# Distance attention on one core: weights read in place from a padded tile, linear term as eight matmuls

## The chip, the cores and the metric

One core of a Trainium2 chip runs the whole program. The metric is the device time of one execution in microseconds. The kernel before took 714.06 us in the median of three runs (710.6, 714.06, 715.25). The profile is one execution, taken by the hardware profiler.

## The reference

Input x is 16 rows of 256 tokens by 64 channels. A depthwise convolution (5 taps, stride 2) leaves 128 tokens, followed by a normalisation over a whole row, an affine map and a PReLU. Then comes `h + attention(layernorm(h))` with 8 heads, and after it a mixture of six small experts with top 2 routing. What matters here are the attention's logits, which are distances and not products:

```
k = x[:, :, None, :] * wk[None, None]                 # 64 channels, 8 heads
score[s, t, h] = -sum_w |q[b,s,h,w] - k[b,t,h,w]| / sqrt(64)
a = softmax over s, with one more logit of zero; a is used transposed and as it is, with two sets of values
```

## The kernel before, in words

The sixteen rows go in eight groups of two (`NG`, `BG`). With |z| = 2 relu(z) - z the distance splits in a sum of relus and a linear term. For each group and each of 16 steps (`NHALF`, in the code "half"), VectorE and ScalarE write relu(q/wk - x) of two tokens for each of four 32-token blocks into one half of the tile `D` (`relu_piece`, L386 on VectorE and L385 on ScalarE: five and three pieces of 128x1024). TensorE then sums them over the channels with 32 matmuls (`distances`, L1013, a matmul of f32 shows as two records): eight heads by four blocks of 32 output tokens, accumulated in PSUM banks 0 to 3 (`R`). A matmul's weight is 128x32, zero but in two columns which hold |wk| of the head; which two is set by the step. These windows are cut out of `hot` (8 heads by 62 columns, |wk| in column 30 for the upper 64 partitions and 31 for the lower) by GpSimd, which copies one window for all heads before each half (`windows`, L305) into the half of `window` that is free. `half_free`, `dve_half`, `act_half` and `win_ready` tie the engines together; D and window have two halves.

The linear term opens R. TensorE multiplies the group's transposed x with `sum_wq` (`sum_opening`, L996, one f32 matmul; the rows of its result are sums over the channels of q with sign, at rows 0, 64 and 96). ScalarE rounds it to bf16 (`first_opening`, L454), VectorE forms the remainder (`subtract_first`, L704, two instructions), GpSimd the remainder of that (`split_opening`, L298), and eight bf16 matmuls with the rows of `head_row` (`start_distances`, L1003) spread it over all tokens of the group.

Attention on a group: `project_q` of the next group (L989, eight f32 matmuls of 64 rows, which VectorE saves at L686), exponentials on ScalarE (L463), the values' matmuls (L1033, L1036), VectorE's normalisation (L721), transposes (L1048), `A` times `V` (L1063), and after them `start_distances` of the next group and its first halves. GpSimd's `copy_x` (L337, L339) fetches x of this and the next group into fixed tiles.

Group 0 is written out, groups 1 to 6 are a loop on every engine (with an inner loop over eight steps of two halves), and group 7 is written out. In group 0 VectorE also normalises the rows of the other groups between its pieces, and GpSimd adds the residual (`residual`, L289 and L291) and takes roots (L280); in group 7 the second half of the network begins. The order of work on each engine is the order in the code.

Of the kernel before, what the change touches and what calls it, by code (L numbers as in the profile page):

```python
# [61 lines left out]
def build(nc, x_t, cols, cols2, rows, out):  # L62
    with ExitStack() as ctx:
# [34 lines left out]
        sum_wq = sb("sum_wq", [P, P])  # L98
        sum_bq = sb("sum_bq", [P, P])
        sum_b = sb("sum_b", [P, 1])  # L100
        sum_q = sb("sum_q", [P, 4])
        half_sgn = sb("half_sgn", [P, 4, C])
        rest = sb("rest", [P, GC])
        bv_parts = ctx.enter_context(nc.sbuf_tensor("bv_parts", [P, 2 * NH * C], BF16))
        bv_rest = sb("bv_rest", [P, 2 * NH * C])
        opening = ctx.enter_context(nc.sbuf_tensor("opening", [P, GC], BF16))
        head_row = ctx.enter_context(nc.sbuf_tensor("head_row", [P, NH, P], BF16))
        hot = sb("hot", [P, NH, 62])
        window = sb("window", [P, 2, NH, 32])
# [95 lines left out]
        x_copied = sem("x_copied")  # L205
        qp_ready = sem("qp_ready")
        q_ready = sem("q_ready")
        sums_ready = sem("sums_ready")
        sum_b_psum, sum_b_ready = sem("sum_b_psum"), sem("sum_b_ready")
        rows_ready = sem("rows_ready")  # L210
        qsum_psum = sem("qsum_psum")
        first_part = sem("first_part")
        rest_ready = sem("rest_ready")
        opening_ready = sem("opening_ready")
# [4 lines left out]
        win_ready = sem("win_ready")  # L219
# [47 lines left out]
        def _(pool):  # L267
# [26 lines left out]
            def split_opening(G):  # L294

                pool.wait_ge(win_ready, G * NHALF + 2)
                pool.wait_ge(rest_ready, G + 1)
                nc.gpsimd.tensor_tensor(opening[96:P, :], rest[96:P, :], opening[96:P, :],  # L298
                                        ALU.subtract).then_inc(opening_ready, 1)

            def windows(G, J, halves=(0, 1)):
                for half in halves:

                    pool.wait_ge(half_free, G * NHALF + J * 2 + (half + 1))
                    nc.gpsimd.tensor_copy(window[:, half, :, :],  # L305
                                          hot[:, :, bass.ds(J * -4 + (30 - 2 * half), 32)]).then_inc(win_ready, 1)

            step(nc.gpsimd.memset(ones[:], 1.0))
            step(nc.gpsimd.memset(minus_half[:], -0.5))
            nc.gpsimd.memset(head_row[:], 0.0).then_inc(rows_ready, 1)  # L310
# [3 lines left out]
            step(nc.gpsimd.tensor_copy(hot[0:C, :, 30], abs_wk[0:C, :]))  # L314
            step(nc.gpsimd.tensor_copy(hot[C:P, :, 31], abs_wk[C:P, :]))
            windows(0, 0)
            pool.wait_ge(win_ready, 2)
# [11 lines left out]
            split_opening(0)  # L329
            pool.wait_ge(opening_ready, 1)  # L330
# [20 lines left out]

            def between(G, last=False):

                copy_x(G + 1, last)


                for half in range(2):
                    nc.gpsimd.tensor_copy(window[:, half, :, :],
                                          hot[:, :, 30 - 2 * half:62 - 2 * half]).then_inc(win_ready, 1)
                split_opening(G + 1)  # L360

            between(0)
# [4 lines left out]
            with pool.Fori(1, STEPS) as J:  # L367
                windows(NG - 2, J)
            between(NG - 2, True)
            pool.wait_ge(const2_loaded, 16)  # L370
            pool.wait_ge(opening_ready, NG)
            nc.gpsimd.tensor_copy(pick_b[:], cst("pick")).then_inc(pick_ready, 1)
            for k in range(2, NHALF):
                windows(NG - 1, k // 2, (k % 2,))
                if k == 9:
                    root(0, 3)
            root(1, 3)
# [11 lines left out]
        def _(act):  # L389
# [61 lines left out]
            def first_opening(G, bank):  # L451

                act.wait_ge(qsum_psum, G + 1)
                nc.scalar.activation(opening[:], ps[:, bank, 0:GC], ACT.Identity, bias=sum_b[:]).then_inc(first_part, 1)  # L454

            def attention(G, last=False):
# [13 lines left out]
                if not last:  # L470
                    first_opening(G + 1, 0)
# [9 lines left out]
            for at in PART_ROWS:  # L481
                nc.scalar.activation(head_row[at:at + 32, :, :],
                                     ident[at:at + 32, at:at + NH].unsqueeze(2).to_broadcast([32, NH, P]),
                                     ACT.Copy).then_inc(rows_ready, 1)
# [8 lines left out]
            act.wait_ge(sum_b_ready, 1)  # L493
            first_opening(0, 3)
# [74 lines left out]
        def _(dve):  # L569
# [130 lines left out]
            def subtract_first(G, bank):  # L700

                dve.wait_ge(first_part, G + 1)
                for to in (rest, opening):
                    ins = nc.vector.scalar_tensor_tensor(out=to[64:P, :], in0=ps[64:P, bank, 0:GC],  # L704
                                                         scalar=sum_b[64:P, :], in1=opening[64:P, :], op0=ALU.add,
                                                         op1=ALU.subtract)
                ins.then_inc(rest_ready, 1)

            def attention(G, last):
# [123 lines left out]
            step(nc.vector.memset(sum_wq[:], 0.0))  # L833
            step(nc.vector.memset(sum_bq[:], 0.0))
            step(nc.vector.tensor_tensor(sum_bq[:, 0:NH], sgn_wk[:], cst("bq"), ALU.mult))
            step(nc.vector.tensor_scalar(sum_bq[:, 0:NH], sum_bq[:, 0:NH], -0.5, None, ALU.mult))
# [6 lines left out]
            for at in PART_ROWS:  # L843
                for i in range(2):
                    rows_i = slice(C * i, C * i + C)
                    ins = nc.vector.tensor_copy(sum_wq[rows_i, at + 4 * i:at + 4 * i + 4], sum_q[rows_i, :])
                if at:
                    ins = nc.vector.tensor_copy(sum_bq[:, at:at + NH], sum_bq[:, 0:NH])
            ins.then_inc(sums_ready, 1)
# [6 lines left out]
            dve.wait_ge(sum_b_psum, 1)  # L856
            nc.vector.tensor_copy(sum_b[:], ps[:, 3, GC:GC + 1]).then_inc(sum_b_ready, 1)
# [12 lines left out]
            dve.wait_ge(sum_b_ready, 1)  # L870
            subtract_first(0, 3)
# [71 lines left out]
        def _(pe):  # L943
# [31 lines left out]
            def weigh_x(n):  # L975

                pe.wait_ge(xt_ready[n], (1, XT_BANKS)[n])
                for b in range(size(EARLY[n])):
                    ins = nc.tensor.matmul(ps[:, 4, b * NH:(b + 1) * NH], XT[0:C, EARLY[n].start + b, :], wk8[0:C, :],
                                           start=(b == 0), stop=True, skip_group_check=True)  # L980
# [13 lines left out]
            def sum_opening(x, bank):  # L994

                nc.tensor.matmul(ps[:, bank, 0:GC], sum_wq[:], x, start=True, stop=True,  # L996
                                 skip_group_check=True).then_inc(qsum_psum, 1)
# [21 lines left out]
            def attention(G, last):  # L1019
                pe.wait_ge(x_copied, G + 1)  # L1020
                pe.wait_ge(o_saved, G + 1)
                if not last:
                    project_q(x_next)
                    pe.wait_ge(e_ready, G * BANKS + 1)
                    sum_opening(x_next[:], 0)
                for b in range(BG):
# [4 lines left out]
                    for half in range(2):  # L1031
                        rows = slice(C * half, C * half + C)
                        nc.tensor.matmul(ps[:, 4 + 2 * b + half, :], head_row[:, 0, :],  # L1033
# [101 lines left out]
            def third_layer(u):  # L1135
# [6 lines left out]
                for g in range(GH):  # L1142
# [16 lines left out]
            pe.wait_ge(sums_ready, 1)  # L1159
            nc.tensor.matmul(ps[:, 3, GC:GC + 1], sum_bq[0:C, :], ones[0:C, 0:1], start=True, stop=True,  # L1160
                             skip_group_check=True).then_inc(sum_b_psum, 1)
# [5 lines left out]
            pe.wait_ge(sum_b_ready, 1)  # L1167
# [127 lines left out]
```

## Time and profile before

| | |
|---|---|
| median of three runs | 714.06 us |
| the three runs | 710.6, 714.06, 715.25 us |
| span of the profiled execution | 713.4 us (no other time of that execution is given) |
| TensorE busy | 655.8 us (92%) |
| VectorE, ScalarE, GpSimd busy | 585.6, 520.0, 106.0 us |
| one looped group | 75.5 us |

Times in the views count from the first instruction of the profiled execution. Busy shares tell how full an engine is, not whether the end waits for it; that is read from the chain of waits. PE is TensorE, PEld its weight loads, DVE VectorE, ACT ScalarE, POOL GpSimd; a q behind the name is the engine's own sequencer.

### The profile page before, as it was taken

What the parts mean: (1) busy time and instruction counts of PE and PEld (TensorE: products, weight loads), DVE (VectorE), ACT (ScalarE), POOL (GpSimd) and SP (SyncE); (2) the same over time, 40 slices, a digit from 0 to 9 for tenths busy, and PEclk for the clock granted to TensorE, in tenths of its full rate; (3) what the DMA queues carried; (4) which work ended last, traced back from release to release, by engine and by line L of the source; (5) the groups of instructions that cost most, each with busy time, mean ns of one, the idle gap of its engine ahead of it and who ended that gap; (6) DMA issues with size and microseconds to landing.
All of it is one profiled execution on the core that took longest, in us unless ns stands there. A gap on an engine that the chain in (4) does not pass through costs nothing.

```text
span 713.4 us, 23098 instructions
## 1 busy us (share of the span) xinstructions
PE 655.8 (92%) x9502; PEld 425.1 (60%) x9502; DVE 585.6 (82%) x931; ACT 520.0 (73%) x746; POOL 106.0 (15%) x172
## 2 busy tenths in 40 slices
PE   5698889999999999999999999999999999899997
PEld 5455555666566665666566656665666656554654
DVE  5899985899689979899699969996999699996342
ACT  4277753888678868888688858886788678876542
POOL 3322530111021101110101011100201021210000
PEclk9689998999999999999999999999999999999999
DMA  6000000000000000000000000000000000000001
GB/s 252 1 2 2 2 1 1 2 0 0 0 1 0 0 0 0 0 0 0 0 0 0 0 0 0 0 0 0 0 0 0 0 1 2 2 2 2 1 0 31
DMA packets 3407, 5.45 MB, mean 8 GB/s; under 512 B 2224, under 2 KB 2608, under 8 KB 3248
## 3 DMA queue, kind: packets, MB, share of 16 engines
q1 hardware_dynamic: 2944, 3.42, 1.4%
q10 hardware_dynamic: 432, 1.59, 0.6%
q8 instruction: 23, 0.38, 0.2%
q14 instruction: 8, 0.07, 0.0%
HBM read 4.49 MB, written 0.52 MB: 7 GB/s over the span
## 4 chain that ended last, share of the span: by engine, by line
PE 49%; DVE 32%; ACT 8%; issue 7%; DVEq 2%; DMA 1%; POOL 1%; ACTq 0%; SPq 0%; POOLq 0%
PE ps L1013 34%; DVE D L386 25%; ACT A L463 5%; PE ps L1063 3%; DVE A L721 2%; DVEq L386 2%; PE ps L1132 2%; ACT D L385 2%; PE ps L1143 1%; PE ps L1120 1%; DVE V L726 1%; DMA xc<-x_t 1%; PE ps L955 1%; PE ps L1003 1%; PE ps L989 1%
## 5 line engine op out<-in xcount | busy, mean ns | idle before, releaser
L1013 PE MATMUL ps<-D,window 128*32 128x256 f32 x8192 | 461.2, 382 | 35.4 <-DVE D L386 23.3
L386 DVE TENSOR_SCALAR D<-qn,neg_x 128x1024 f32<-128x1024 f32 x640 | 453.1, 779 | 32.3 <-PE ps L1013 31.9
L385 ACT ACTIVATE D<-qn,neg_x 128x1024 f32<-128x1024 f32 x384 | 412.6, 1145 | 69.6 <-PE ps L1013 60.7
L1013 PEld LDWEIGHTS ps<-D,window 128*32 128x32 f32 x8192 | 300.2, 110 | 193.2 <-issue 74.8
L305 POOL COPY window<-hot 128x256 f32 (+1 forms) x114 | 56.1, 492 | 396.5 <-PE ps L1013 396.4
L463 ACT ACTIVATE A<-ps,neg_xw 128x128 f32<-128x128 f32 x128 | 44.9, 402 | 31.2 <-PE ps L1013 31.2
L686 DVE TENSOR_SCALAR qn<-ps,const,inv_wk 128x256 f32<-128x256 f32 x64 | 29.8, 538 | 31.5 <-PE ps L989 31.5
L1036 PE MATMUL ps<-const,x_now 64*128 64x512 f32 x64 | 36.0, 642 | 0.0
L463 ACT ACTIVATION_READ_ACCUMULATOR A<-ps,neg_xw 128x1 f32 x128 | 31.0, 242 | 0.0
L469 ACT ACTIVATE V<-ps 128x1024 f32<-128x1024 f32 x8 | 8.3, 1038 | 25.7 <-PE ps L1036 25.7
L809 DVE TENSOR_TENSOR D<-D,ps 128x512 f32<-128x512 f32 x12 | 8.2, 687 | 21.8 <-ACT D L546 21.8
L1063 PE MATMUL ps<-AT,V 128*64 128x128 f32 x256 | 25.5, 276 | 0.2 <-ACT AT L474 0.2
L1063 PE MATMUL ps<-A,V 128*64 128x128 f32 x256 | 25.1, 273 | 0.0
L337 POOL COPY x_now<-XT 128x256 f32 (+1 forms) x8 | 6.1, 756 | 115.5 <-PE ps L1036 114.8
L721 DVE TENSOR_TENSOR A<-A,rden 128x512 f32<-128x512 f32 x32 | 21.8, 723 | 0.3
L1048 PEld LDWEIGHTS ps<-const,A 128*128 128x128 f32 x128 | 13.7, 141 | 9.9 <-DVE A L721 5.0
L1048 PE MATMUL ps<-const,A 128*128 128x128 f32 x128 | 17.5, 280 | 1.9 <-DVE A L721 1.1
L474 ACT ACTIVATE AT<-ps 128x512 f32<-128x512 f32 x32 | 16.7, 613 | 2.3 <-PE ps L1048 2.3
L280 POOL TENSOR_TENSOR small<-small,minus_half 128x2 f32<-128x2 f32 (+1 forms) x6 | 11.9, 1984 | 40.9 <-DVE small L655 33.1
L1033 PEld LDWEIGHTS ps<-bv_parts,head_row 128*128 128x128 bf16 x32 | 3.1, 97 | 24.2 <-issue 18.6
L1063 PEld LDWEIGHTS ps<-AT,V 128*64 128x64 f32 x256 | 15.9, 137 | 1.7 <-issue 1.7
L1063 PEld LDWEIGHTS ps<-A,V 128*64 128x64 f32 x256 | 16.4, 137 | 0.0
(150 smaller groups left out, 359.8 us busy)
## 6 DMA issues: line engine op xcount, KB each, us to landing
const<-cols SPq DMA_DIRECT2D x1, 1708.5 KB, 12.2
const<-cols ACTq DMA_DIRECT2D x1, 640.0 KB, 7.1
xc<-x_t SPq DMA_DIRECT2D x1, 520.0 KB, 8.9
row<-rows ACTq DMA_DIRECT2D x1, 512.0 KB, 8.3
out<-D SPq DMA_DIRECT2D x2, 256.0 KB, 2.6
row<-rows ACTq DMA_DIRECT2D x1, 405.0 KB, 4.8
xc<-x_t SPq DMA_DIRECT2D x2, 130.0 KB, 7.3
xc<-x_t SPq DMA_DIRECT2D x1, 260.0 KB, 8.4
```

What stands on the lines that cost most here:

```text
L305: nc.gpsimd.tensor_copy(window[:, half, :, :], hot[:, :, bass.ds(J * -4 + (30 - 2 * half), 32)]).then_inc(win_ready, 1)
L385: return nc.scalar.activation(dst, qn[:, :, b, :], ACT.Relu, bias=minus_x)
L386: return nc.vector.tensor_scalar(dst, qn[:, :, b, :], minus_x, 0.0, ALU.add, ALU.max)
L463: e = nc.scalar.activation(A[:, hd, b, :], R[:, hd, b * T:(b + 1) * T], ACT.Exp, scale=-0.25, bias=flat(neg_xw[:])[:, bass.ds(G * (BG * NH ...
L474: nc.scalar.activation(AT[:, 2 * k:2 * k + 2, :, :], ps[:, AT_BANK + k, :].rearrange("p (h b t) -> p h b t", h=2, b=BG), ACT.Copy).then_in ...
L686: ins = nc.vector.tensor_scalar(qn[:, hd, :, :], ps[:, 4 + 2 * turn + bank, k * GC:(k + 1) * GC].rearrange("p (b t) -> p b t", b=BG), cst( ...
L721: nc.vector.tensor_tensor(A[:, hs, :, :], A[:, hs, :, :], rden[:, hs, :].unsqueeze(3).to_broadcast([P, HEADS_PER_BANK, BG, T]), ALU.mult). ...
L1013: ins = nc.tensor.matmul(R[32 * g:32 * g + 32, hd, :], window[:, half, hd, :], D[:, half, g, hd * GC:(hd + 1) * GC], start=False, stop=Fal ...
L1036: ins = nc.tensor.matmul(ps[:, 4 + 2 * b + half, :], x_now[rows, b, :], wv[rows, :], start=False, stop=True, skip_group_check=True)
L1048: ins = nc.tensor.transpose(ps[:, AT_BANK + k, n * T:(n + 1) * T], A[:, 2 * k + n // 2, n % 2, :], ident)
L1063: ins = nc.tensor.matmul(ps[C * b:C * b + C, 6, 0:T], V[:, b, d, hd * C:(hd + 1) * C], (AT, A)[d][:, hd, b, :], start=(hd == 0 and d == 0) ...
L1132: nc.tensor.matmul(ps[:, 2 + u % 2, :], cst("w2")[:, e * P:(e + 1) * P], H1[:, u % 2, :], start=True, stop=True).then_inc(h2_psum, 1)
```

## The change

`window`, its copies and `win_ready` go; `distances` reads its weights from `hot`, at an offset that must be a constant, so TensorE's inner loop is written out eightfold. The split opening goes with `sum_wq`, `sum_b`, `rest`, `opening` and `head_row`. In its place stand eight f32 matmuls: `lin_w` holds the summed weights of each head repeated in 128 columns, for heads 0 to 3 on the upper 64 partitions and 4 to 7 on the lower ones, and x streams past. The bias's part goes into `weigh_x` (one matmul more), which feeds the exponentials' bias. GpSimd's `copy_x` now waits for the linear part.

```
             sum_q = sb("sum_q", [P, 4])
+            lin_w = sb("lin_w", [P, 4, P])
+            sum_bq = sb("sum_bq", [P, NH])
+        part_rows = ctx.enter_context(nc.sbuf_tensor("part_rows", [P, P], BF16))
-        window = sb("window", [P, 2, NH, 32])
...
 GpSimd
-            windows(0, 0)
...
-            split_opening(0)
...
             def copy_x(G, last):
                 pool.wait_ge(vp_ready, G * BG + BG)
-                pool.wait_ge(qsum_psum, G + 1)
+                pool.wait_ge(lin_psum, G + 1)
...
-            for k in range(2, NHALF):
-                windows(0, k // 2, (k % 2,))
-                if k == 9:
-                    root(1, 2)
-                if k in (12, 14):
-                    residual((k - 12) // 2)
+            root(1, 2)
+            for part in range(2):
+                residual(part)
...
-            with pool.Fori(1, NG - 2) as G:
-                with pool.Fori(1, STEPS) as J:
-                    windows(G, J)
-                between(G)
+            with pool.Fori(2, NG - 1) as G:
+                copy_x(G, False)
...
 ScalarE, in attention
-                if not last:
-                    first_opening(G + 1, 0)
 VectorE, in attention
-                    subtract_first(G + 1, 0)
...
 VectorE, at the start (eight small copies into sum_wq and sum_bq before)
+            nc.vector.tensor_copy(lin_w[:], sum_q[:].unsqueeze(2).to_broadcast([P, 4, P])).then_inc(sums_ready, 1)
...
 TensorE
             def weigh_x(n):
...
+                ins = nc.tensor.matmul(ps[:, 4, 0:size(EARLY[n]) * NH], ones[0:C, :],
+                                       sum_bq[0:C, :].unsqueeze(1).to_broadcast([C, size(EARLY[n]), NH]),
+                                       start=False, stop=True, skip_group_check=True)
...
-            def start_distances(G):
-                pe.wait_ge(opening_ready, G + 1)
-                for hd in range(NH):
-                    nc.tensor.matmul(R[:, hd, :], head_row[:, hd, :], opening[:],
-                                     start=(hd % HEADS_PER_BANK == 0), stop=False, skip_group_check=True)
+            def linear_part(x):
+                for m in range(4):
+                    for i in range(2):
+                        rows = slice(C * i, C * i + C)
+                        ins = nc.tensor.matmul(R[:, 4 * i + m, :], lin_w[rows, m, :], x[rows, :, :],
+                                               start=(m % HEADS_PER_BANK == 0), stop=False, skip_group_check=True)
+                ins.then_inc(lin_psum, 1)
             def distances(G, J, halves=(0, 1)):
                 for half in halves:
-                    pe.wait_ge(win_ready, G * NHALF + J * 2 + (half + 1))
                     pe.wait_ge(dve_half, G * NHALF + J * 2 + (half + 1))
                     pe.wait_ge(act_half, G * NHALF + J * 2 + (half + 1))
+                    at = 30 - 2 * (2 * J + half)
...
-                            ins = nc.tensor.matmul(R[32 * g:32 * g + 32, hd, :], window[:, half, hd, :],
+                            ins = nc.tensor.matmul(R[32 * g:32 * g + 32, hd, :], hot[:, hd, at:at + 32],
...
 TensorE, in attention
-                    sum_opening(x_next[:], 0)
...
-                    start_distances(G + 1)
+                    linear_part(x_next)
...
             with pe.Fori(1, NG - 1) as G:
-                with pe.Fori(0, STEPS) as J:
+                for J in range(STEPS):
                     distances(G, J)
                 attention(G, False)
```

## Rows read from the trace of the kernel before

**Rows 1.** The page, busy us of each engine (share of the span).
```profile
PE 655.8 (92%) x9502; PEld 425.1 (60%) x9502; DVE 585.6 (82%) x931; ACT 520.0 (73%) x746; POOL 106.0 (15%) x172
```
**Rows 2.** Chain of waits in a looped group: start us, us, what.
```profile
304.86 3.69 PE ps L1013 x64
...
309.59 2.74 DVE D L386 x4
312.42 3.69 PE ps L1013 x64
```
**Rows 3.** Timeline of one period: start us, us, engine line op [idle before].
```profile
312.42 7.11 PE L1013 MATMUL ps<-D,window 128*32 128x256 f32 x128 [0.45 <-DVE D L386]
316.28 0.40 POOL L305 COPY window<-hot 128x256 f32 x1 [3.70 <-PE ps L1013]
316.33 4.51 ACT L385 ACTIVATE D<-qn,neg_x 128x1024 f32<-128x1024 f32 x4 [0.97 <-PE ps L1013]
316.35 0.88 DVE L386 TENSOR_SCALAR D<-qn,neg_x 128x1024 f32<-128x1024 f32 x1 [0.58 <-PE ps L1013]
```
**Rows 4.** L1013 in the looped groups (busy, mean ns, idle); L386's min/median/max ns.
```profile
L1013 PE MATMUL ps<-D,window 128*32 128x256 f32 x6144 | 341.5, 380 | 18.8 <-DVE D L386 18.8
...
L386 DVE TENSOR_SCALAR D<-qn,neg_x x640: 733/743/2864, 32.6 to 646.2; 128x1024 f32<-128x1024 f32 x160
```
**Rows 5.** Timeline and chain of the first group; last, GpSimd's second addition.
```profile
42.15 0.90 DVE L386 TENSOR_SCALAR D<-qn,neg_x 128x1024 f32<-128x1024 f32 x1 [0.57 <-PE ps L1013]
84.98 3.67 DVE L386 TENSOR_SCALAR D<-qn,neg_x 128x1024 f32<-128x1024 f32 x2
85.29 2.82 POOL L289 TENSOR_TENSOR base<-h,xn2x 128x1024 f32<-128x1024 f32 x1
88.17 0.74 POOL L305 COPY window<-hot 128x256 f32<-128x256 f32 x1
90.88 5.35 PE ps L1013 x64
L291 POOL TENSOR_TENSOR base<-base,row x1: 2820/2820/2820, 96.7 to 96.7; 128x1024 f32<-128x1024 f32 x1
```
**Rows 6.** Durations of L721 and L989's loads (ns); timeline of one attention part.
```profile
L721 DVE TENSOR_TENSOR A<-A,rden x32: 681/686/885, 120.2 to 662.1; 128x512 f32<-128x512 f32 x32
L989 PEld LDWEIGHTS ps<-x_next,const x112: 182/187/334, 113.8 to 570.1; 64*128 64x128 f32 x112
266.62 2.00 PE L989 MATMUL ps<-x_next,const 64*128 64x256 f32 x16
281.19 1.05 PE L1003 MATMUL ps<-opening,head_row 128*128 128x256 bf16 x8
282.16 4.31 PE L1013 MATMUL ps<-D,window 128*32 128x256 f32 x76
```
**Rows 7.** Timeline of the start.
```profile
23.22 0.81 PE L996 MATMUL ps<-XT,sum_wq 128*128 128x256 f32 x2 [0.47 <-ACT XT L408]
23.96 2.08 PE L989 MATMUL ps<-XT,const 64*128 64x256 f32 x8
32.86 1.86 PE L1003 MATMUL ps<-opening,head_row 128*128 128x256 bf16 x8 [0.53 <-DVE small L617]
109.75 3.73 PE L979 MATMUL ps<-wk,XT 64*128 64x8 f32 x28
```
**Rows 8.** Busy us (count) and DMA by stretch (36:131, 206.7:584); branch; landing.
```profile
206.63:282.16 75.53, 71.73 (x1143) 46.66 (x1142) 65.16 (x99) 60.49 (x87) 9.14 (x19) 1.00 0.00 0
q8 instruction: 9, 0.15, 0.6%
DMA packets 0, 0.00 MB, mean 0 GB/s; under 512 B 0, under 2 KB 0, under 8 KB 0
L1188 PEldq COMPARE_BRANCH x6: 67/209/233, 205.0 to 582.6; - x6
out<-D SPq DMA_DIRECT2D x2, 256.0 KB, 2.6
```

More of the change, by code:

```diff
@@ L205, in build @@
         x_copied = sem("x_copied")
+        lin_psum = sem("lin_psum")
         qp_ready = sem("qp_ready")
@@ L218, in build @@
         bv_ready = sem("bv_ready")
-        win_ready = sem("win_ready")
+        hot_ready = sem("hot_ready")
         dve_half, act_half = sem("dve_half"), sem("act_half")
@@ L292, in residual @@
                                             ALU.add).then_inc(base_ready, 1)
[L294 to L306, printed above, removed]
             step(nc.gpsimd.memset(ones[:], 1.0))
             step(nc.gpsimd.memset(minus_half[:], -0.5))
-            nc.gpsimd.memset(head_row[:], 0.0).then_inc(rows_ready, 1)
+            nc.gpsimd.memset(part_rows[:], 0.0).then_inc(rows_ready, 1)
             pool.wait_ge(rows_ready, 1)
@@ L313, in _ @@
             pool.wait_ge(wk_ready, 1)
-            step(nc.gpsimd.tensor_copy(hot[0:C, :, 30], abs_wk[0:C, :]))
-            step(nc.gpsimd.tensor_copy(hot[C:P, :, 31], abs_wk[C:P, :]))
-            windows(0, 0)
-            pool.wait_ge(win_ready, 2)
+            nc.gpsimd.tensor_copy(hot[0:C, :, 30], abs_wk[0:C, :]).then_inc(hot_ready, 1)
+            nc.gpsimd.tensor_copy(hot[C:P, :, 31], abs_wk[C:P, :]).then_inc(hot_ready, 1)
             pool.wait_ge(bv_first, 1)
@@ L328, in _ @@
             pool.wait_ge(bv_ready, 1)
-            split_opening(0)
-            pool.wait_ge(opening_ready, 1)
             root(1, 1)
@@ L350, in _ @@
             copy_x(0, False)
[L352 to L362, printed above, removed]
-            with pool.Fori(1, NG - 2) as G:
-                with pool.Fori(1, STEPS) as J:
-                    windows(G, J)
-                between(G)
-            with pool.Fori(1, STEPS) as J:
-                windows(NG - 2, J)
-            between(NG - 2, True)
+            copy_x(1, False)
+            with pool.Fori(2, NG - 1) as G:
+                copy_x(G, False)
+            copy_x(NG - 1, True)
             pool.wait_ge(const2_loaded, 16)
-            pool.wait_ge(opening_ready, NG)
+            pool.wait_ge(x_copied, NG)
             nc.gpsimd.tensor_copy(pick_b[:], cst("pick")).then_inc(pick_ready, 1)
[L373 to L377, printed above, removed]
+            for n in range(2):
+                root(n, 3)
         def relu_piece(engine, G, J, half, g, b):
@@ L449, in pieces @@
                     piece.then_inc(act_half, 1)
-            def first_opening(G, bank):
-                act.wait_ge(qsum_psum, G + 1)
-                nc.scalar.activation(opening[:], ps[:, bank, 0:GC], ACT.Identity, bias=sum_b[:]).then_inc(first_part, 1)
             def attention(G, last=False):
@@ L481, in _ @@
             for at in PART_ROWS:
-                nc.scalar.activation(head_row[at:at + 32, :, :],
-                                     ident[at:at + 32, at:at + NH].unsqueeze(2).to_broadcast([32, NH, P]),
+                nc.scalar.activation(part_rows[at:at + 32, :], ident[at:at + 32, at:at + 1].to_broadcast([32, P]),
                                      ACT.Copy).then_inc(rows_ready, 1)
@@ L492, in _ @@
             save_xt(0, (0,))
-            act.wait_ge(sum_b_ready, 1)
-            first_opening(0, 3)
             square(1, 1)
@@ L698, in pieces @@
                     piece.then_inc(dve_half, 1)
[L700 to L707, printed above, removed]
             def attention(G, last):
@@ L830, in _ @@
             nc.vector.tensor_scalar(wk8[:], abs_wk[:], -0.125, None, ALU.mult).then_inc(wk_ready, 1)
[L833 to L836, printed above, removed]
+            step(nc.vector.tensor_tensor(sum_bq[:], sgn_wk[:], cst("bq"), ALU.mult))
+            step(nc.vector.tensor_scalar(sum_bq[:], sum_bq[:], 0.125, None, ALU.mult))
             dve.wait_ge(qv_loaded, 16)
@@ L842, in _ @@
             step(nc.vector.tensor_reduce(sum_q[:], half_sgn[:], AX.X, ALU.add))
[L843 to L849, printed above, removed]
+            nc.vector.tensor_copy(lin_w[:], sum_q[:].unsqueeze(2).to_broadcast([P, 4, P])).then_inc(sums_ready, 1)
             dve.wait_ge(rows_loaded, 16)
@@ L869, in _ @@
             negate_x(0)
-            dve.wait_ge(sum_b_ready, 1)
-            subtract_first(0, 3)
             conv_centre(1)
@@ L978, in weigh_x @@
                 for b in range(size(EARLY[n])):
-                    ins = nc.tensor.matmul(ps[:, 4, b * NH:(b + 1) * NH], XT[0:C, EARLY[n].start + b, :], wk8[0:C, :],
-                                           start=(b == 0), stop=True, skip_group_check=True)
+                    nc.tensor.matmul(ps[:, 4, b * NH:(b + 1) * NH], XT[0:C, EARLY[n].start + b, :], wk8[0:C, :],
+                                     start=(b == 0), stop=False, skip_group_check=True)
+                ins = nc.tensor.matmul(ps[:, 4, 0:size(EARLY[n]) * NH], ones[0:C, :],
+                                       sum_bq[0:C, :].unsqueeze(1).to_broadcast([C, size(EARLY[n]), NH]),
+                                       start=False, stop=True, skip_group_check=True)
                 ins.then_inc(xw_psum[n], 1)
@@ L992, in project_q @@
                     ins.then_inc(qp_ready, 1)
-            def sum_opening(x, bank):
-                nc.tensor.matmul(ps[:, bank, 0:GC], sum_wq[:], x, start=True, stop=True,
-                                 skip_group_check=True).then_inc(qsum_psum, 1)
-            def start_distances(G):
-                pe.wait_ge(opening_ready, G + 1)
-                for hd in range(NH):
-                    nc.tensor.matmul(R[:, hd, :], head_row[:, hd, :], opening[:],
-                                     start=(hd % HEADS_PER_BANK == 0), stop=False, skip_group_check=True)
+            def linear_part(x):
[5 more added lines that the diff above has]
+                ins.then_inc(lin_psum, 1)
             def distances(G, J, halves=(0, 1)):
                 for half in halves:
-                    pe.wait_ge(win_ready, G * NHALF + J * 2 + (half + 1))
                     pe.wait_ge(dve_half, G * NHALF + J * 2 + (half + 1))
                     pe.wait_ge(act_half, G * NHALF + J * 2 + (half + 1))
+                    at = 30 - 2 * (2 * J + half)
                     for hd in range(NH):
                         for g in range(TQ):
-                            ins = nc.tensor.matmul(R[32 * g:32 * g + 32, hd, :], window[:, half, hd, :],
+                            ins = nc.tensor.matmul(R[32 * g:32 * g + 32, hd, :], hot[:, hd, at:at + 32],
                                                    D[:, half, g, hd * GC:(hd + 1) * GC],
@@ L1023, in attention @@
                     project_q(x_next)
-                    pe.wait_ge(e_ready, G * BANKS + 1)
-                    sum_opening(x_next[:], 0)
                 for b in range(BG):
@@ L1032, in attention @@
                         rows = slice(C * half, C * half + C)
-                        nc.tensor.matmul(ps[:, 4 + 2 * b + half, :], head_row[:, 0, :],
+                        nc.tensor.matmul(ps[:, 4 + 2 * b + half, :], part_rows[:],
                                          bv_parts[:, 512 * half:512 * half + 512], start=True, stop=False,
@@ L1157, in _ @@
             sum_tokens(0, 1)
-            pe.wait_ge(sums_ready, 1)
-            nc.tensor.matmul(ps[:, 3, GC:GC + 1], sum_bq[0:C, :], ones[0:C, 0:1], start=True, stop=True,
-                             skip_group_check=True).then_inc(sum_b_psum, 1)
             for g in range(3, NG):
@@ L1166, in _ @@
             pe.wait_ge(qv_loaded, 16)
-            pe.wait_ge(sum_b_ready, 1)
-            sum_opening(XT[:, 0:BG, :], 3)
             project_q(XT[:, 0:BG, :], (0,))
@@ L1175, in _ @@
             pe.wait_ge(rows_ready, 1 + PARTS)
+            pe.wait_ge(hot_ready, 2)
             pe.wait_ge(conv_saved, 1)
             pe.wait_ge(var_ready[1], 1)
-            start_distances(0)
+            pe.wait_ge(sums_ready, 1)
+            linear_part(XT[:, 0:BG, :])
             for k in range(NHALF):
```

13 lines of the change are left out of this document (removed).

## The prediction

> **What bounds the kernel now.** Four views, in this order. The page's busy shares [rows 1] show TensorE busy for 92% of the span and VectorE for 82%: neither is free, so I asked which wait ends last. The chain of waits in one of the six looped groups [rows 2] repeats every 7.56 us (304.86 to 312.42): 3.69 us of TensorE at L1013, VectorE's pieces at L386 (the last four of them are one row of 2.74 us). The timeline of one such period [rows 3] shows why. D has two halves. TensorE runs both (7.11 us), then sits idle 0.45 us; VectorE restarts as soon as the first half is released and hands it back after five pieces (0.8 for the first and 2.74: 3.53 us). So a period is one TensorE half (3.7) plus five pieces (3.53) plus hand-overs (0.3), and not twice the busier engine: 2 x 3.46 us for TensorE would be 6.9. ScalarE idles 0.97 us there against VectorE's 0.58: its three pieces don't decide. Between groups lies the attention part, 15 us of the 75.5 us of a group [rows 8], where the chain goes through ScalarE's exponentials, VectorE's multiplies at L721, then TensorE. The third view, the rows of single instructions, prices what is removed; the fourth, the DMA view, tells what the loop costs in code loading.
>
> **GpSimd's window copies go.** They never hold TensorE in the looped groups: no such wait stands there, 18.8 us of TensorE's idle time there is put down to VectorE [rows 4]. But each copy starts 0.07 us before a VectorE piece, and that piece takes 0.88 us [rows 3], where the median is 0.743 [rows 4]; with pieces pitched at 0.66 us, VectorE loses 0.145 us. One such loss in each period is on the cycle above: seven periods per group (the eighth ends in attention), six groups: 42 x 0.145 = 6.1 us. The other half's loss is off the cycle: that half starts when TensorE releases it, 0.2 us earlier than it would be needed. The new period is 7.42 us, still above TensorE's 6.9 and above what ScalarE needs. In the first group, unrolled and bound by VectorE (it also normalises the other fourteen rows), six pieces of about 0.9 us [one in rows 5] stand on the path: 0.9 us. In the last group some four: 0.5 us. Together 7.5 us. The Trainium skill ("SBUF — State Buffer", Who interferes with whom) says that the later of the two is fully blocked until the first one ends. By that rule a piece would lose the 0.33 us that are left of the copy, and 42 of them 14 us; the row has 0.145, so the sum goes by the row, and the larger price is a rival.
>
> **GpSimd's copies of x move.** They waited for the opening's matmul and V, now for the linear part, some 7 us later. In their old place the first of them slows the last multiply at L721 from 0.686 to 0.885 us [rows 6], on the chain in six attention parts: -6 x 0.2 = -1.2 us. In the new place they meet VectorE's pieces for the second half of the next group, which TensorE wants 3.5 us later: nothing; uncovered, they would cost 0.3 us a group. The cast of pick moves with them, into the last group's pieces, equally covered.
>
> **The split opening goes.** Per group: one f32 matmul at L996 (0.70 us), ScalarE's 0.47 us at L454, VectorE's two at L704 (about 0.9), GpSimd's 1.17 at L298. L996 lies in the shadow of the exponentials, where TensorE waits for VectorE anyway. The others lie beside TensorE's 64 matmul records at L1063 and only make the first pieces of the next group earlier, whose end (281.7 and 281.8) is 0.4 us ahead of TensorE already [rows 6]: 0. What is late next there is TensorE itself.
>
> **The linear part comes.** It stands where the eight bf16 matmuls at L1003 stood: from the last AV matmul straight into them and from them straight into L1013, no wait between. Those take 1.05 us, start to start 0.97 (281.19 to 282.16). Eight f32 matmuls of 64 rows by 256 columns, alternating between the two row halves and two banks, stand in the trace as project_q at L989: 2.00 us, 1.92 start to start by its sixteen records [rows 6]. So +0.94 us for each of seven transitions, +6.6 us. Bounds: 0 if the pieces of the next group were late anyway (they aren't), and twice 1.92 less 0.97 = 2.9 us a group if the row halves didn't overlap. The first group's linear part is covered: it starts when the variance row lets it, and the first pieces end 3.3 us later.
>
> **Start.** After the first transpose, L996 goes (23.22 to 23.96), and VectorE's pair at L704 too (24.89 to 25.8) [rows 7]. VectorE then waited until 26.6 for sum_tokens, which stands behind L996 on TensorE, so 0.74 us come free. Against it: TensorE runs there at the lower of its two clock levels (L989 2.08 us for half of what takes 2.00 later), so the linear part would be 3.6 us instead of L1003's 1.86 and end some 0.3 us behind the pieces: -0.5. The earlier DVE copies and memsets that go (some 1.2 us before 11.2 us) are covered by the convolution, which holds TensorE until 12.4. The bias in weigh_x: one more f32 matmul of 112 columns behind 28 records that take 3.73 us [rows 7], two records of 0.133 us, with VectorE waiting: +0.3.
>
> **GpSimd's other work moves up.** With no windows between them, both residual additions run back to back as soon as xn is there (85.1 us). Today the second stands at 96.7, where ScalarE and the transposes set the pace. The first blocks a piece for 2.86 us instead of 0.74 [rows 5]. A window copy issued at 88.17 got in ahead of the next piece, so the second addition will too, and there VectorE is the bound: the chain goes through the blocked pieces to L1013 at 90.88. +2.1 us. Bounds: 0, if VectorE's pieces win until it idles at 94.1, and 2.1 plus some 0.7 if TensorE's longer idle time lengthens the slow clock behind it (the 64 records at 90.88 took 5.35 us instead of 3.69) [rows 2, 5].
>
> **The unrolled loop.** No trace row shows its price. A looped group executes 1143 matmul records and 1142 weight loads, but with one of eight steps in the code (the others repeat it) that is some 500 instructions, and between 206.7 and 584 us there isn't one DMA packet; in the unrolled first group nine packets of code come in (0.15 MB, so 16 KB or about 256 instructions each) [rows 8], hidden: no wait of TensorE there is put down to a DMA. After the change the body has about 2300 instructions. Straight-line loading stays hidden, ten packets a group. The jump back is the open point, five times. Lower bound 0: the code stays resident, as three blocks do now. Upper: the target must be loaded while TensorE waits; a packet takes 1.0 us (0.6% of 16 engines' 95 us over 9), the shortest landing in the trace is 2.6 us, two blocks one after the other 5.2. Cover: the branch executes at 205.0 and TensorE starts L1013 at 206.63, 1.6 us [rows 8], plus 0.94 for the longer linear part = 2.5. So 0 to 2.8 us each; I take 0.2 (one landing less the cover): +1.0.
>
> **The sum.** -7.5 - 1.2 - 0.5 + 6.6 + 0.3 + 2.1 + 1.0 = +0.8 us on the profiled execution. Its span is 713.4 us, inside the three times shown (710.6 to 715.25, median 714.06), so I put the difference on the median: 714.9, **715 us**.
>
> **Rivals.**
> **Code loading is not hidden.** Each jump back waits for two loads in a row, 2.8 us beyond the cover: five times that instead of 1.0 is +13, 728 us. For: ten blocks don't look like three. Against: the loads need not be in a row. It ends slower, and decides from 1.5 us a jump (721). The Trainium skill ("Runtime: NRT & Kernel Launch", Instruction fetch mechanics) gives TensorE 128 KiB, 2048 instructions, and warns that a taken branch out of the window stalls; no row here shows a limit. Chance 0.18.
> **The copies cost more than the one row says**: they blocked pieces whole, 42 x 0.33 instead of 6.1 is 8 us more, 707 us. Against: 0.88 is read, not inferred. 0.08.
> **The linear part is free**: something hides it and 6.6 us fall away, 708 us. Against: no wait stands between L1063, L1003 and L1013. 0.14.
> **Weights read in place load slower.** Windows are packed 32 floats, hot has rows of 62 read at even offsets. If a half went from 3.46 to 3.7 us, 128 halves bring 30 us: 745. Against: L989 takes its weights from column 149 of a packed tile at 187 ns a load of 128 columns [rows 6], in the full stream of its matmuls. 0.05.
> **My forecast**, with its small terms: 711 to 719 us, chance 0.55.
>
> A kernel like this is told from no change at about 1%, 707 to 721. Faster holds part of the second and third rival, 0.11; slower most of the first, the fourth, 0.20; within 1%: 0.69. The range reaches from the linear rival to most of the loading one: 707.5 to 725.
>
> **What would show it.** The looped period: 7.42 us, all pieces at 0.74. Group to group 75.5 - 1.0 - 0.2 + 0.94 + 0.2 = 75.4. L1063's end to L1013 1.9 us. Last L721 at 0.69. GpSimd's additions end near 90.5 and L1013's thirteenth half starts 1 us later than now. In the DMA view some ten code packets per group; TensorE idle ahead of L1013 at a group's start would be the loading. A period at 7.56 would break the main gain, one below 7.3 the cycle argument.

## The result: 2.1% slower, and the profile after

The changed kernel took 728.57 us in the median of four runs (727.22 to 730.48), the kernel before 713.8 us beside it: 1.0215 times as long, 95% interval 1.018 to 1.025. The forecast was 715 us, no change that can be told, with a range up to 725: the time lies outside the range, and a loss came where no change was forecast. The profiled execution's span went from 713.4 to 727.2 us, +13.8. A run over 1.5% above the fastest of its kernel counts as slow and is left out of the ratios; here that is one run of e4, at 750.48 us.

The page of the changed kernel, its busy shares and the instruction queue:

```profile
PE 660.6 (91%) x9552; PEld 394.6 (54%) x9552; DVE 558.3 (77%) x905; ACT 515.5 (71%) x738; POOL 30.8 (4%) x36
...
q8 instruction: 85, 1.39, 0.8%
```

Against [rows 1], GpSimd lost over two thirds of its work and VectorE 27 us, as meant. The queue that brings TensorE's code has 85 packets where it had 23. The gain is there in the chain of waits of a looped group (start us, us, what):

```profile
296.19 3.71 PE ps L934 x64
...
300.80 2.75 DVE D L339 x4
...
303.60 3.71 PE ps L934 x64
```

VectorE's row in the timeline of the same period:

```profile
300.13 6.76 DVE L339 TENSOR_SCALAR D<-qn,neg_x 128x1024 f32<-128x1024 f32 x10 [0.65 <-PE ps L934]
```

The period is 7.41 us (296.19 to 303.60) where it was 7.56 [rows 2]. The pieces aren't faster: only the one that collided with a copy of GpSimd has become as short as the others (the second starts 0.67 us after it, 300.13 to 300.80, where it was 0.8). The loss stands between two groups. Timeline of TensorE, changed kernel, from the linear part on:

```profile
283.72 2.00 PE L923 MATMUL ps<-x_next,lin_w 64*128 64x256 f32 x16
287.48 2.35 PE L934 MATMUL ps<-D,hot 128*32 128x256 f32 x36 [1.76 <-issue]
290.56 5.37 PE L934 MATMUL ps<-D,hot 128*32 128x256 f32 x92 [0.72 <-issue]
```

The linear part comes as forecast, 2.00 us. Then TensorE idles 1.76 us with no engine named (the label "issue"), runs 36 matmul records, idles 0.72 us, and goes on. VectorE's first pieces had long been done, and the pieces for the third half come late because the first half is released late. The sequencer's own row says what it was at, min/median/max in ns:

```profile
L1104 PEldq COMPARE_BRANCH  x6: 83/3497/3632, 205.0 to 597.5; - x6
```

That is the branch of the loop over groups. Before, it took 67/209/233 ns [rows 8]; now it takes 3.5 us when it is taken and 83 ns when it falls through at the end. Two windows of the DMA view, 284.8 to 286 us (in the branch) and 287.8 to 289.2 us (ahead of the second idle time). Each window is cut into forty slices, and a packet stands in the slice in which it starts:

```profile
DMA  0009000000000000000000000000000000000000
...
q8 instruction: 1, 0.02, 4.9%
...
DMA  0090000000000000000000000000000000000000
...
q8 instruction: 1, 0.02, 5.1%
```

There is no packet from 281 to 284.8, from 286 to 287.8, nor from 289.2 to 291.8. So each load is one packet of about 1 us (4.9% of sixteen engines over 1.2 us is 0.94, 5.1% over 1.4 is 1.14). The first starts at 284.9 and has come in by 285.8, and the weight load ahead of 287.48 starts 1.6 us later; the second starts at 287.9 and has come in by 289.0, and TensorE goes on at 290.56. The second packet starts only 0.4 us after the first block's code has begun to run.

**Where 13.8 us come from**, by starts of L1013 (now L934): start of the first half -0.9 (36.07 to 35.13); first group up to its twelfth half -1.9; twelfth and thirteenth half, beside GpSimd's additions, +2.7 (13.67 to 16.34); the first attention part +0.8; six looped groups +14.3; last group -1.1. One group of the loop that ends with a jump and one that doesn't, busy us of PE, PEld, DVE, ACT, POOL (count), clock:

```profile
208.93:287.48 78.55, 72.67 (x1148) 43.02 (x1149) 61.90 (x96) 60.31 (x85) 0.77 (x2) 1.00 0.01 2
522.89:599.33 76.44, 72.60 (x1149) 42.99 (x1149) 61.30 (x95) 58.52 (x84) 0.00 (x0) 1.00 0.01 2
```

The first begins behind a jump and ends with one; the sixth, the second row here, begins behind one and leaves without.

### The profile page after: what moved, and what is told of

The parts are those of the page before. It is cut to its first block, busy times and chain, and to the rows that moved or that the text cites. A ratio compares the mean times of both kernels' runs of the same rounds, so it can differ in the third digit from the quotient of the medians.

```text
span 727.2 us, 22620 instructions
## 1 busy us (share of the span) xinstructions
PE 660.6 (91%) x9552; PEld 394.6 (54%) x9552; DVE 558.3 (77%) x905; ACT 515.5 (71%) x738; POOL 30.8 (4%) x36
## 4 chain that ended last, share of the span: by engine, by line
PE 50%; DVE 32%; ACT 8%; issue 7%; DVEq 2%; DMA 1%; ACTq 0%; POOL 0%; SPq 0%; POOLq 0%
PE ps L934 33%; DVE D L339 26%; ACT D L338 5%; PE ps L955 3%; DVEq L339 2%; DVE qn L629 2%; PE ps L1051 2%; PE ps L1062 1%; ACT A L411 1%; PE ps L913 1%; PE ps L982 1%; PE ps L1039 1%; PE ps L952 1%; DMA xc<-x_t 1%; PE ps L876 1%
## 5 line engine op out<-in xcount | busy, mean ns | idle before, releaser
L934 PE MATMUL ps<-D,hot 128*32 128x256 f32 x8192 | 463.7, 382 | 40.8 <-DVE D L339 24.8
L339 DVE TENSOR_SCALAR D<-qn,neg_x 128x1024 f32<-128x1024 f32 x640 | 436.8, 756 | 73.3 <-PE ps L934 73.1
L934 PEld LDWEIGHTS ps<-D,hot 128*32 128x32 f32 x8192 | 265.8, 110 | 236.9 <-DVE D L339 60.0
L955 PE MATMUL ps<-const,x_now 64*128 64x512 f32 x64 | 35.9, 641 | 0.0
L311 POOL COPY x_now<-XT 128x256 f32 (+1 forms) x8 | 3.9, 481 | 505.3 <-PE ps L923 490.4
L952 PE MATMUL ps<-bv_parts,part_rows 128*128 128x512 bf16 x32 | 12.6, 395 | 7.2 <-DVE qn L629 7.2
L952 PEld LDWEIGHTS ps<-bv_parts,part_rows 128*128 128x128 bf16 x32 | 3.1, 96 | 29.0 <-issue 18.6
L420 ACT ACTIVATE AT<-ps 128x512 f32<-128x512 f32 x32 | 16.7, 611 | 2.3 <-PE ps L967 2.3
```

What stands on the lines that cost most here:

```text
L339: return nc.vector.tensor_scalar(dst, qn[:, :, b, :], minus_x, 0.0, ALU.add, ALU.max)
L420: nc.scalar.activation(AT[:, 2 * k:2 * k + 2, :, :], ps[:, AT_BANK + k, :].rearrange("p (h b t) -> p h b t", h=2, b=BG), ACT.Copy).then_in ...
L934: ins = nc.tensor.matmul(R[32 * g:32 * g + 32, hd, :], hot[:, hd, at:at + 32], D[:, half, g, hd * GC:(hd + 1) * GC], start=False, stop=Fal ...
L952: nc.tensor.matmul(ps[:, 4 + 2 * b + half, :], part_rows[:], bv_parts[:, 512 * half:512 * half + 512], start=True, stop=False, skip_group_ ...
L955: ins = nc.tensor.matmul(ps[:, 4 + 2 * b + half, :], x_now[rows, b, :], wv[rows, :], start=False, stop=True, skip_group_check=True)
```

## The experiments

Each is timed beside the kernel before, whose median was 714.52 us beside e1 to e4 and 713.77 beside e5 to e8.

**e1: no jump back.** TensorE's groups written out, on the changed kernel:

```
-            with pe.Fori(1, NG - 1) as G:
+            for G in range(1, NG - 1):
```

> The changed kernel with groups 1 to 6 written out on TensorE, so that no jump back is left; all else as it is. Theory (each of five jumps back makes TensorE wait for code, some 3.4 us: 2.0 ahead of a group's first half and 1.1 to 1.4 inside it): about 17 us less, 711.5 us, first halves of all groups 3.48 us apart, and the straight-line loading stays hidden. Rival (a body that loads its code is slow by itself, or the linear part and its order cost more than 0.94 us a group): 726 to 729 us, and TensorE idles ahead of each group as before.

Measured 712.56 us (710.77 to 714.37, ten runs), 0.9975 of the kernel before (0.9957 to 0.9992). A group of it:

```profile
359.23:434.38 75.15, 71.68 (x1149) 42.05 (x1149) 61.90 (x97) 60.34 (x86) 0.77 (x2) 1.00 0.01 2
```

Same work, same counts, 3.4 us less than behind and ahead of a jump. (In one of its six groups the granted clock fell for some 10 us, which cost that group 4.6 us; the other five agree.) 467.6 us for six groups have become six times 75.15, 450.9, where the clock stays up: the five jumps cost 16.7 us together. Its waits of TensorE from 210 to 584 us name no issue, and code comes in from 208 to 600 us:

```profile
PE ps L934 <- DVE D L339: 10.0, 35, 0.3
PE ps L955 <- DVE qn L629: 7.3, 5, 1.5
...
q8 instruction: 48, 0.79, 0.9%
```

(The 1.5 us at L955 is the same wait as the changed kernel's 1.1 us at L952: this trace lacks 8 of the 32 records of L952, so the wait seems to last until the matmul behind it.) Straight-line loading is hidden, as the prediction had it. And what the change does without the jump is 0.4 us a group: -1.1 by seven shorter periods, -0.2 at the last multiply, +0.9 by the linear part.

**e2: the jump alone.** The kernel before, TensorE's inner loop written out:

```
             with pe.Fori(1, NG - 1) as G:
-                with pe.Fori(0, STEPS) as J:
+                for J in range(STEPS):
                     distances(G, J)
```

> The kernel before with one thing of the change alone: TensorE's inner loop of eight steps written out inside the loop over groups. Theory (code loading at the jump): the body no longer stays resident, five jumps at about 3.4 us: 714 + 17 = 731 us. Rival (the cost in the changed kernel comes from the weights in place or the linear part): 714 us.

Measured 729.62 us (727.3 to 729.83), 1.0214 (1.0175 to 1.0254). With windows and opening untouched, a loss as large as the change's is there, in the same place (timeline, TensorE):

```profile
282.26 1.05 PE L1003 MATMUL ps<-opening,head_row 128*128 128x256 bf16 x8
285.43 5.89 PE L1013 MATMUL ps<-D,window 128*32 128x256 f32 x94 [2.12 <-issue]
```

Its six looped groups take 467.3 us where six of 75.52 are 453.1, so a jump costs 2.8 us here. The first wait is as long as in the changed kernel (some 2 us), the second shorter: first to second half 3.64 to 3.99 us behind a jump, 3.48 without one.

**e3: half the length.** The kernel before with four steps written out, so a body of about 1260 instructions:

```
-                with pe.Fori(0, STEPS) as J:
-                    distances(G, J)
+                with pe.Fori(0, STEPS // 4) as J4:
+                    for J in range(4):
+                        distances(G, J4 * 4 + J)
```

> The kernel before with TensorE's inner loop written out by four steps (two passes of four), a body of about 1260 instructions instead of about 500 or 2290. Theory (it costs only where the body outgrows what stays resident, somewhere between 3 and 9 blocks): 714 us, and code packets between group 2 and group 6 none. Rival (every longer body must be loaded again at each jump): 731 us if the two outer jumps cost the same, more if the inner jump misses too.

Measured 714.51 us (710.97 to 715.02), 0.999 (0.997 to 1.001). From 206 to 584 us:

```profile
DMA packets 0, 0.00 MB, mean 0 GB/s; under 512 B 0, under 2 KB 0, under 8 KB 0
```

So it is not the length as such. A body of some 1260 instructions stays resident from the second pass on and costs nothing, one of some 2290 doesn't. The Trainium skill ("Runtime: NRT & Kernel Launch", Instruction fetch mechanics) puts TensorE's instruction memory at 2048 instructions; both runs agree with that, and neither narrows it down further.

**e4: the code moved by 80 instructions.** The changed kernel with unused matmuls where TensorE waits at the start:

```
             pe.wait_ge(pool_step, 1)
+            for _ in range(20):
+                nc.tensor.matmul(ps[:, 7, 0:8], ones[0:32, :], ones[0:32, 0:8], start=True, stop=True,
+                                 skip_group_check=True)
```

> The changed kernel with twenty small matmuls (80 instructions, results unused) at the very start, where TensorE waits for the first rows, so that the loop's body starts 8 instead of 184 instructions into a block of 256. Theory (at a jump two blocks are loaded one after the other, since only 72 instructions are left in the first): the second wait, 0.8 to 1.4 us inside a group's first half, goes, the first one of 2.0 us stays: five times 1.2 is 6 us less, 722.5 us. Rival (the price is one per jump wherever the code lies): 728.5 us with the same two gaps.

Half right. Timeline of TensorE at a jump:

```profile
296.10 2.00 PE L923 MATMUL ps<-x_next,lin_w 64*128 64x256 f32 x16
300.24 4.52 PE L934 MATMUL ps<-D,hot 128*32 128x256 f32 x80 [2.14 <-ACT D L338]
```

The second wait is gone: from the first to the second half of a group behind a jump it is 3.45 us, 4.3 to 4.8 in the changed kernel; the first wait is still 2.1 us (put down to ScalarE, whose pieces had ended). A group with a jump on either side and the full clock takes 77.1 us, so a jump costs 2.0 us instead of 3.3. So two blocks were loaded in a row because only 72 instructions of the first lay behind the jump's target. But the time rose to 742.24 us (739.25 to 745.83 in three runs), 1.0369 (1.0312 to 1.0426). Stretches in three groups' attention parts, clock in the third column from the right:

```profile
283.00:293.50 10.50, 10.50 (x43) 6.13 (x44) 10.30 (x17) 4.09 (x8) 0.00 (x0) 0.52 0.00 0
365.00:375.50 10.50, 10.50 (x43) 6.25 (x44) 10.40 (x17) 4.12 (x7) 0.00 (x0) 0.52 0.00 0
447.00:457.00 10.00, 10.00 (x36) 5.84 (x37) 9.93 (x17) 3.82 (x6) 0.00 (x0) 0.50 0.00 0
```

TensorE's granted clock stood at the lower of its two levels (1.2 GHz) for some 10 us in three groups, 4.7 us lost each, and for 20 us in the first attention part, 6.3 us more than in the changed kernel. The two profiles' spans lie 16.8 us apart: the lower clock takes 20.4, a later first half 2.4, and the jumps give 6.6 back. In the looped groups of the kernel before and of the changed kernel the clock never stands there.

**e5: the additions held back.** e1 with

```
             for part in range(2):
+                pool.wait_ge(half_free, 13 + 2 * part)
                 residual(part)
```

> The changed kernel with TensorE's groups written out and GpSimd's two residual additions held back to where the kernel before had them (first after the thirteenth half is free to be filled, second two halves later). Theory (back to back they block two of VectorE's pieces in a stretch where it is the bound): the twelfth half of group 0 shrinks from 8.54 to 6.5 us and the next from 7.3 to about 6.9, so 2.5 us less than with the groups written out alone, 710 us. Rival (the additions cost the same wherever they stand): 712.5 us.

Measured 708.38 us (706.01 to 714.1), 0.9943 (0.9912 to 0.9974). VectorE, GpSimd and TensorE around the first addition, in the changed kernel and then in e5:

```profile
82.22 10.27 DVE L339 TENSOR_SCALAR D<-qn,neg_x 128x1024 f32<-128x1024 f32 x9
82.44 2.77 POOL L281 TENSOR_TENSOR base<-h,xn2x 128x1024 f32<-128x1024 f32 x1 [8.72 <-issue]
85.29 2.68 POOL L283 TENSOR_TENSOR base<-base,row 128x1024 f32<-128x1024 f32 x1
89.90 2.36 PE L934 MATMUL ps<-D,hot 128*32 128x256 f32 x20 [4.88 <-DVE D L339]
```

```profile
80.98 8.83 DVE L340 TENSOR_SCALAR D<-qn,neg_x 128x1024 f32<-128x1024 f32 x10
81.28 2.67 POOL L281 TENSOR_TENSOR base<-h,xn2x 128x1024 f32<-128x1024 f32 x1 [8.81 <-DVE xn2x L606]
86.55 3.67 PE L935 MATMUL ps<-D,hot 128*32 128x256 f32 x36 [2.78 <-DVE D L340]
```

Back to back the two additions stretch nine pieces to 10.27 us and keep TensorE idle for 4.88; apart, ten take 8.83 and TensorE waits 2.78. The twelfth half takes 6.44 us instead of 8.54, the next 6.79 instead of 7.27 in e1 (7.80 in the changed kernel): 2.6 us less than e1, where 2.5 was forecast. The medians, each against the kernel before beside it, differ by 3.4; the trace shows no second gain, and the clock of the two profiles isn't the same.

**e6: the split opening kept.** From the kernel before: weights in place and groups written out as in e1, GpSimd's windows gone, additions as in e5, `split_opening` and then `copy_x` on GpSimd:

```
-                    pe.wait_ge(win_ready, G * NHALF + J * 2 + (half + 1))
...
-                            ins = nc.tensor.matmul(R[32 * g:32 * g + 32, hd, :], window[:, half, hd, :],
+                            ins = nc.tensor.matmul(R[32 * g:32 * g + 32, hd, :], hot[:, hd, at:at + 32],
...
+            with pool.Fori(2, NG - 1) as G:
+                pool.wait_ge(x_copied, G)
+                split_opening(G)
+                pool.wait_ge(opening_ready, G + 1)
+                copy_x(G, False)
```

> As the last one, but with the split bf16 opening of the kernel before in place of the eight f32 matmuls: weights read in place, groups written out, residuals where they were, copies of x behind the opening's split. Theory (the f32 linear part costs 0.94 us more per transition than L1003, and its bias matmul 0.3): seven transitions, 7 us less than the last one, 703 us; the clock doesn't fall in the looped groups, since TensorE has the opening's matmul in its wait ahead of the values, as before. Rival (nothing gained by the opening, its small instructions on ScalarE and VectorE are on the path): 710 us.

Measured 706.33 us (701.25 to 708.94, four runs), 0.9871 (0.9817 to 0.9925): faster than both kernels, and the lowest median of all versions, though its interval overlaps those of e5 and e8. Two stretches of it, a group and the first attention part:

```profile
355.36:429.59 74.23, 71.71 (x1143) 41.64 (x1142) 63.68 (x99) 60.56 (x87) 2.53 (x3) 1.00 0.01 2
111.00:128.00 17.00, 17.00 (x48) 7.65 (x46) 10.37 (x19) 4.98 (x15) 1.53 (x2) 0.52 0.01 1
```

A group takes 0.92 us less than in e1: the linear part's price, where 0.94 was worked out. The whole fell 2 us instead of 7 against e5. The two profiles, which both have 17 us at the lower level in the first attention part (the kernel before has 6.8), lie 4.2 us apart in span (711.0 and 706.9): six groups give 5.2 us (450.9 less 445.7), and the first half starts 2.2 us later. How much of the rest is the clock, the medians don't say.

**e7: writing out alone.** The edit of e1 on the kernel before, its inner loop written out as well.

> The kernel before with TensorE's groups written out and nothing else. Theory (without jumps straight-line loading of nine blocks a group is hidden): 714 us, as before. Rival (loading steals something in every group, which the gains of the other versions hide): 717 us or more.

Measured 714.3 us (711.13 to 715.35), 1.001 (0.9991 to 1.0029): it costs nothing and brings nothing, so the gains of the other versions aren't due to it.

**e8: a filler for the clock.** e5 with

```
                 if not last:
                     project_q(x_next)
+                    pe.wait_ge(e_ready, G * BANKS + 1)
+                    nc.tensor.matmul(ps[:, 0, 0:GC], lin_w[:, 0, :], x_next[:], start=True, stop=True,
+                                     skip_group_check=True)
```

> As the first one of this call, with one f32 matmul of 256 columns whose result is thrown away where the kernel before had the opening's (behind project_q, 0.7 us). In the two versions before with the written-out or shifted code TensorE waited 1.5 us for q ahead of the values' matmuls where it had waited 0.5, and in one group of five and three of six the granted clock fell to the lower level for 10 us, at 4.6 to 4.8 us each. Theory (that longer wait lets the clock fall): no fall after 131 us in any profile, 708 us and a narrower spread than the first. Rival (it falls by itself): still one or two groups 4.6 us longer, same times as the first.

Measured 707.98 us (706.38 to 709.64, five runs), 0.9923 (0.9891 to 0.9955). The waits of TensorE ahead of the values' matmuls fall to what they were:

```profile
PE ps L956 <- DVE qn L630: 2.6, 5, 0.5
```

No group of this profile shows a lower clock after the first attention part, and the runs lie within 3.3 us where e5's ten lie within 8.1. But no looped group of e5's profile shows a lower clock either, and neither does the changed kernel's, with the same wait of 1.1 us. What differs between the two profiles is the first attention part, where e5 has 17.0 us at the lower level and e8 6.8 (e5's row first):

```profile
109.70:126.70 17.00, 16.64 (x46) 7.61 (x46) 14.38 (x25) 4.60 (x14) 0.00 (x0) 0.51 0.00 1
107.40:114.20 6.80, 6.43 (x30) 5.00 (x30) 2.20 (x6) 3.72 (x22) 0.00 (x0) 0.53 0.00 0
```

From the first group's last half to the next group's first it is 26.0 us in e8 instead of 30.6. Four of e5's runs, the profiled one among them, stand at 712.8 to 714.1 us, none of these five. So the theory about the looped groups was not put to the test. The filler costs nothing; five runs and one profile don't show that it is the reason for the rest.

## Why the prediction was wrong, point by point

**The unrolled loop.** This is the step that failed. The jump was named as the open point, and its price in the sum was 0.2 us (one landing of 2.6 less a cover of 2.5), with 2.8 as the upper end. It is 3.3 us (16.7 over five), beyond that end: the term of +1.0 us measured +16.7. Three sizes were wrong. A load isn't a landing of 2.6 us: the branch takes 3.5, since the packet is followed by 1.5 us before the first instruction runs. The cover is 1.8 us, not 2.5: where the branch falls through, it starts at 597.5 and the next half at 599.33. I had added 0.94 us for the longer linear part, but the branch does not come earlier by that; it is executed with 26 matmul and load records still to start ahead of the first half (30 in the kernel before), and at the jump of the timeline above that is at 283.9, 0.2 us after the linear part's start. From the branch at 205.0 to the first half at 208.93 it is 3.9 us; less 1.8 that is the first wait of 2.1. And the sum had left out the second block in a row, 1.1 us a jump in the mean, which the rival had; e4 shows that this depends on where the target lies in its block. The mechanism of the first rival is what happened: slower, by five jumps of two loads. Its 728 us was right in time (728.6) in part by luck, as five jumps cost 16.7 us and not 14, and the rest of the change came to -2.9 and not -0.2. It had 0.18; the body of some 2290 instructions and the absence of any row that showed more than three blocks resident should have weighed more than "they need not be in a row". The Trainium skill ("Runtime: NRT & Kernel Launch", Instruction fetch mechanics) warns of a stall where a taken branch leaves the window, and this body shows it. As to the window of two pages that it names there, e3 differs: on TensorE a body of five blocks is not loaded again.

**GpSimd's window copies.** Forecast -6.1 us in the looped groups by a period of 7.42 us; measured 7.40 (starts in e1: 3.48 and 3.92), -6.5. The rival by which a whole copy blocks the piece, 14 us, didn't come: with the copies gone, a period is 0.155 us shorter. The Trainium skill ("SBUF — State Buffer", Who interferes with whom) has the later one wait until the other ends, which by the copy's recorded end would be 0.33; for this pair the measured 0.155 decides. In the last group 0.5 us was too little: its seven periods give 1.1. In the first group, of 1.9 us up to the twelfth half 1.4 stand in the first half alone (5.76 to 4.40), and those aren't the copies': e6, which has no copies but the old opening, still takes 5.38. The halves behind it give 0.5 to 0.8 (the changed kernel and e6), where 0.9 was forecast.

**Copies of x** moved and the last multiply fell to its common length, forecast 0.69:

```profile
L655 DVE TENSOR_TENSOR A<-A,rden x32: 681/684/693, 120.7 to 675.9; 128x512 f32<-128x512 f32 x32
```

**The linear part**: +0.94 forecast, 0.92 between e1 and e6. The rival that it is free fell with it. **The start**: -0.5 forecast, -0.9 between these two profiles. But the first half starts at 34.7 to 36.1 us in four profiles with the old start (the kernel before, e2, e3, e7) and at 33.9 to 35.4 in four with the new one (the changed kernel, e1, e5, e8): -0.4 in the mean, within that spread. **The bias** in weigh_x cost more than the +0.3 forecast. From its 28 records to project_q it is 4.8 us (109.60 to 114.42) where it was 4.1 (109.75 to 113.84):

```profile
109.60 3.86 PE L900 MATMUL ps<-wk,XT 64*128 64x8 f32 x28
113.31 0.74 PE L902 MATMUL ps<-sum_bq,ones 64*128 64x112 f32 x2
114.42 3.79 PE L913 MATMUL ps<-x_next,const 64*128 64x256 f32 x16 [0.37 <-DVE neg_xw L620]
```

**Weights read in place** load as fast as windows: half to half 3.48 us against 3.45 to 3.48.

**GpSimd's other work**: right in place and sign, +2.1 forecast; +2.7 against the kernel before, and +2.1 in e1. The upper end, 2.8, held the longer idle time of TensorE and its slow clock after it.

Without the jump the rest of the sum was -0.2 us; e1, the same kernel without it, measured -2.0 against the kernel before. Its profile has no lower clock in the first attention part and one in a looped group, so the difference isn't assigned to terms.

## What to carry to other kernels

An offset that must be a constant turns a loop into written-out code, and its price is at the back branch, not in the code: count the instructions of the body, and if it outgrows what stays resident, write out all passes (free here) or keep the body short. Read the sequencer's COMPARE_BRANCH row: 0.2 us is a jump at home, 3.5 one that loads. When an engine loses the work that spaced its other work out, look at what that other work then collides with; one wait put that right here, for 2.6 us.

## What the runs showed of the hardware

At a jump to code that isn't resident, a block comes as one packet of about 1 us, its first instruction runs some 1.5 us after that, and the packet of the next block starts only 0.3 to 1.0 us later still (at the changed kernel's five jumps); with 72 instructions left in the first block TensorE stalled twice, with 248 once. A written-out stream of one 16 KB block about every 8 us (48 in 392 us) cost nothing. The granted clock fell to its lower level for some 10 us in one looped group of e1 and in three of e4, 4.6 to 4.7 us each. Both lack the opening's matmul (0.7 us) ahead of the values, but so do the changed kernel and e5, whose looped groups show none of it, and e6, which has that matmul, shows 17 us of it in its first attention part. Why there and not in the neighbouring groups, which run the same code, stays open.
